# First tile's scores from unrounded rows, tokens in pairs per partition, and new orders in a cross-attention and feed-forward kernel

## What was changed

- The first tile (groups M = 0 to 3, `PLAIN = 4`): rotated fp32 queries and keys go into the stacks with two scatters a job, the keys into `kstack[1]`, and the scores are fp32 matmuls on them. Their maxima are transposed without the split on GpSimd and go into the stack as 8 rows instead of 16. Batch 0's keys still go as six parts into `kstack[0]` for the second tile.
- Tokens 2p and 2p+1 of a batch lie in partition p, instead of p and p+128: loads of x, context and positions and the stores follow this.
- The angles: both frequencies by one multiplication with a small constant tile, and the cosine's argument as pi/2 - |a|.
- Filler matmuls write to a named bank and wait until it is free; 87 instead of 67, in groups of three.
- The orders of all five engines are new. The first query rotation is on VectorE instead of GpSimd, and `ldpos` is ScalarE's first DMA.

```diff
--- before.py
+++ after.py
@@ orders, PE_ORDER (first lines)
-id.10 cT.0@0 id.4 xT.0.0@1 id.3 TR.0@2 id.4 K.0@3 id.9 Q.0.0@4 xT.0.1@5 id.9 Q.0.1@6 V.0@0 TR.1@1 id.28 B.0.1@23
-B.0.2@45 B.0.3@76 B.0.4@02 B.0.5@14 cT.1@5 B.0.6@05 K.1@2 xT.1.0@3 V.1@6 MT.0@7 Q.1.0@3 xT.2.0@2 MT.1@6 TR.2@7
-TR.3@1 cT.2@5 B.1.7@2376 K.2@5 B.2.8@4103 MT.2@7 Q.2.0@2 B.3.9@6543 PV.0@1 B.4.10@0752 MT.3@6 xT.3.0@1
...
+id.3@0 id.3@0 id.3@0 id.3@0 id.3@0 cT.0@0 id.3@1 id.3@1 id.3@1 TR.0@1 V.0@2 id.3@3 xT.0.0@3 K.0@4 xT.0.1@5 id.3@6
+id.3@6 Q.0.0@6 id.3@7 id.3@7 cT.1@7 id.3@0 Q.0.1@0 id.3@1 id.3@1 TR.2@1 id.3@3 id.3@3 TR.1@3 id.3@4 xT.1.0@4 id.3@5
+B.0.1@56 B.0.4@02 B.0.2@13 B.0.3@76 B.0.6@54 B.0.5@23 K.1@0 MT.0@4 V.1@1 Q.1.0@7 MT.1@4 xT.2.0@3 id.3@2 cT.2@2
+id.3@6 id.3@6 B.1.7@6140 B.2.8@5237 Q.2.0@6 MT.2@0 K.2@5 MT.3@3 TR.3@2 B.3.9@4710 PV.0@6 B.4.10@3254 xT.3.0@1
+B.5.11@0672 B.6.12@5341 id.3@2 id.3@2 B.7.13@2607 B.8.14@3154 MT.4@7 Q.3.0@2 MT.5@0 PV.2@7 B.9.15@3106 PV.3@2 PV.1@0
+B.10.16@1352 MT.6@7 o.0@4 id.3@0 id.3@0 B.11.17@0623 B.12.18@7514 PV.4@2 MT.7@6 aT.0@0 B.14.20@3542 W.0@6 MT.8@1
...
@@ ACT_ORDER, SP_ORDER (first lines)
-ldx.0.0 ldpos ldc.0 probe ldwq ldc.2 ldup.0 stackk.0 acT.0 sin.0 axT.0.0 wpermk aTR.0 wpermq sin.1 hi.k.0
-axT.0.1 sc.k.0.3 sc.k.0.4 hi.q.0.0 sc.q.0.0.0 sc.q.0.0.4 sc.q.0.0.3 hi.q.0.1 exptab sc.q.0.1.5 sc.q.0.1.2 aV.0
...
+ldpos ldx.0.0 ldwq stackk.0 ldc.2 probe acT.0 sin.0 aTR.0 wpermk wpermq axT.0.0 sin.1 axT.0.1 sc.k.0.6 sc.q.0.0.6
+hi.k.0 sc.k.0.3 aV.0 aTR.2 lddown.2 ldvec.0 aTR.1 acT.1 hi.q.0.1 sc.q.0.1.2 axT.1.0 exptab aMT.0 sc.q.0.1.5 sc.k.0.4
...
-ldc.1 ldx.1.0 ldwkv ldx.2.0 ldx.3.0 ldx.0.1 ldwout sc.k.0.0 sc.k.0.2 sc.k.0.1 sc.q.0.0.2 sc.q.0.0.1 sc.q.0.0.5
-sc.k.0.5 ldc.3 ldvec.1 sc.q.0.1.0 lddown.3 sc.q.0.1.3 sc.q.0.1.1 sc.q.0.1.4 sM.0 ldup.1 ldexpert.1 sc.k.1.1
...
+ldc.0 ldx.0.1 ldwkv ldx.1.0 ldx.2.0 ldx.3.0 ldc.1 ldc.3 sc.k.0.7 sc.q.0.0.7 ldwout sc.q.0.1.0 sc.k.0.2 sc.q.0.1.1
+sc.k.0.0 sc.q.0.1.3 lddown.0 sM.0 sc.q.0.1.4 lddown.1 sc.k.0.5 sc.k.0.1 sM.1 sM.3 sM.2 sc.q.1.0.1 sc.q.1.0.2
...
@@ -139,10 +137,13 @@
 
         if e[0] == "B":
             return burst_units(e)
-        return [] if e[0] in ("dnb", "id") else [("dn",) + e[1:]] if e[0] == "dna" else [e]
-
-    BANK, TURN, used = {}, {}, [0] * NBANK
+        return [] if e[0] == "dnb" else [("dn",) + e[1:]] if e[0] == "dna" else [e]
+
+    BANK, TURN, FILLER, used = {}, {}, [], [0] * NBANK
     for e, banks in zip(pe_order, banks_of(PE_ORDER)):
+        if e[0] == "id":
+            FILLER.append((banks[0], used[banks[0]]))
+            continue
         for unit, bank_no in zip(units_of(e), banks, strict=True):
             BANK[unit], TURN[unit] = bank_no, used[bank_no]
...
             w, b, n = e[1], e[2], cols(e)
             taken(eng, ("K", b) if w == "k" else ("Q", b, e[3]))
+            if b == 1:
+                eng.wait_ge(k_plain if w == "k" else q_sent[0, 0], 32)
             for before in jobs_before(e):
-                eng.wait_ge(lo_ready[before], 1)
+                if parts_of(before) == 6:
+                    eng.wait_ge(lo_ready[before], 1)
             r, c, d = rotated[w], by_cos[w], by_sin[w]
             ins = eng.tensor_tensor(r[:, 0, n], c[:, 0, n], d[:, 1, n], ALU.subtract)
             ins = eng.tensor_tensor(r[:, 1, n], c[:, 1, n], d[:, 0, n], ALU.add)
@@ -344,8 +355,16 @@
         def to_stack(eng, e, waited):
 
             w, b, c = e[1], e[2], e[-1]
+            n = cols(e)
+            if c >= 6:
+                to, const, sent = (kstack[1], k_const[1], k_plain) if w == "k" else (qstack[0], q_const[0], q_sent[0, 0])
+                if (e[1:-1], "plain") not in waited:
+                    waited.add((e[1:-1], "plain"))
+                    eng.wait_ge(rotated_ready[job(e[:-1])], 1)
+                    eng.wait_ge(const, 1)
+                eng.dma_start(to[c % 2::8, :, n].bitcast(f32), rotated[w][:, c % 2, n]).then_inc(sent, 16)
+                return
             high = c < 4
-            n = cols(e)
             stacks, const = (kstack, k_const) if w == "k" else (qstack, q_const)
             at = b % len(stacks)
             copy = (0, 1, 2)[c // 2] if w == "k" else (0, 2, 1)[c // 2]
@@ -354,8 +373,9 @@
                 waited.add((e[1:-1], high))
                 eng.wait_ge((hi_ready if high else lo_ready)[job(e[:-1])], 1)
                 eng.wait_ge(const[at], 1)
-                if b >= len(stacks):
-                    eng.wait_ge(st_full, max(ST_NO[M, i] for M in range(T * NM * (b - 1)) for i in range(HG)) + 1)
+                if w == "k" and b >= 1:
+                    last = PLAIN if b == 1 else T * NM * (b - 1)
+                    eng.wait_ge(st_full, max(ST_NO[M, i] for M in range(last) for i in range(HG)) + 1)
             source = (hi if high else lo)[w]
             eng.dma_start(stacks[at][2 * copy + half::8, :, n].bitcast(f32), source[:, half, n].bitcast(f32))\
                 .then_inc(k_sent[b] if w == "k" else q_sent[b, e[3]], 16)
@@ -393,22 +413,23 @@
 
         block = stack.enter_context(nc.Block())
 
-        xv = x.rearrange("b (t p) d -> p (b t) d", p=P)
-        cv = ctx_in.rearrange("b (t p) d -> p (b t) d", p=P)
+        xv = x.rearrange("b (p t) d -> p b t d", t=T)
+        cv = ctx_in.rearrange("b (p t) d -> p b t d", t=T)
         by_rows = lambda w: w.rearrange("(k p) n -> p k n", p=P)
 
         def load(eng, e):
 
             what = e[0]
             if what == "ldpos":
-                eng.dma_start(pos_sb[:], pos.rearrange("b (t p) a -> p (b t) a", p=P)).then_inc(ld_pos, 16)
+                eng.dma_start(pos_sb[:].rearrange("p (b t) a -> p b t a", t=T), pos.rearrange("b (p t) a -> p b t a", t=T))\
+                    .then_inc(ld_pos, 16)
             elif what == "ldc":
                 b = e[1]
-                eng.dma_start(c_sb[:, T * b:T * (b + 1), :], cv[:, T * b:T * (b + 1), :]).then_inc(ld_c[b], 16)
+                eng.dma_start(c_sb[:, T * b:T * (b + 1), :], cv[:, b, :, :]).then_inc(ld_c[b], 16)
             elif what == "ldx":
                 b, p = e[1], e[2]
-                u = slice(0, 1) if (b, p) == (0, 0) else slice(1, 2) if b == 0 else slice(T * b, T * (b + 1))
-                eng.dma_start(x_sb[:, u, :], xv[:, u, :]).then_inc(ld_x[b, p], 16)
+                t = slice(p, p + 1) if b == 0 else slice(0, T)
+                eng.dma_start(x_sb[:, T * b:T * (b + 1), :][:, t, :], xv[:, b, t, :]).then_inc(ld_x[b, p], 16)
             elif what == "ldwkv":
                 eng.dma_start(wkv[:], Wkv).then_inc(ld_wkv, 16)
             elif what == "ldwq":
...
@@ -445,12 +466,16 @@
                     M = e[1]
                     b, t, m = place(M)
                     taken(sp, ("MT", M))
-                    sp.dma_start(qstack[b][MROW::Q // 2, 2 * m:2 * m + 2, tile(t)].bitcast(f32), mT[M % 2][:].bitcast(f32))\
-                        .then_inc(m_sent[M % 2], 16)
+                    if M < PLAIN:
+                        to, of = qstack[b][MROW::Q], mT_plain[M % 2][:]
+                    else:
+                        to, of = qstack[b][MROW::Q // 2], mT[M % 2][:].bitcast(f32)
+                    sp.dma_start(to[:, 2 * m:2 * m + 2, tile(t)].bitcast(f32), of).then_inc(m_sent[M % 2], 16)
                 elif what == "out":
                     u = e[1]
                     sp.wait_ge(fin_ready, NTH["fin", u])
-                    sp.dma_start(out[u // T, tile(u % T), :], x_sb[:, u, :]).then_inc(out_done, 16)
+                    sp.dma_start(out[u // T].rearrange("(p t) d -> p t d", t=T)[:, u % T, :], x_sb[:, u, :])\
+                        .then_inc(out_done, 16)
             sp.wait_ge(out_done, 16 * U)
 
         @block.gpsimd
@@ -465,6 +490,8 @@
             for e in pool_order:
                 what = e[0]
                 if what == "ident":
+                    pool.memset(freq[:, 0:1], 1.0)
+                    pool.memset(freq[:, 1:2], FREQ1)
                     pool.memset(ones[:], 1.0).then_inc(ones_ready, 1)
                     link(pool.memset(neg_half[:], -0.5))
                     link(pool.memset(ident[:], 0.0))
@@ -512,7 +539,7 @@
                 elif what == "mh":
                     M = e[1]
                     taken(pool, LAST_RD[M])
-                    if M >= 2:
+                    if M >= PLAIN + 2:
                         filled(pool, ("MT", M - 2))
                     of = mneg[M % NNEG][:]
                     high, low = (mnat[M % 2][:, :, part, :] for part in range(2))
...
@@ -596,7 +624,8 @@
                     M = e[1]
                     if M >= 2:
                         act.wait_ge(m_sent[M % 2], 16 * (M // 2))
-                    copy(("MT", M), mT[M % 2][:], bg(("MT", M))[0:4 * HG, 0:P])
+                    to = (mT_plain if M < PLAIN else mT)[M % 2]
+                    copy(("MT", M), to[:], bg(("MT", M))[0:(2 if M < PLAIN else 4) * HG, 0:P])
                 elif what == "ex":
                     M, i = e[1], e[2]
                     k = ST_NO[M, i]
@@ -657,29 +686,31 @@
```

(122 more changed lines are left out.)

90 lines of the change are left out of this document (28 added, 62 removed).

## The program it belongs to

```
def apply_axial_rope(x, pos):            # pos has 2 axes, 2 frequencies each
    ang = pos[..., :, None] * freqs
    ...
    x1, x2 = (xr[..., 0], xr[..., 1])
    out = jnp.stack([x1 * cos - x2 * sin, x1 * sin + x2 * cos], axis=-1)

# attention on layernorm(x), added to x
q = (x @ Wq).reshape(b, n, N_HEADS, HEAD_DIM)
k, v = jnp.split(ctx @ Wkv, 2, axis=-1)
q = apply_axial_rope(q, pos_map)
k = apply_axial_rope(k, ctx_pos_map)
logits = jnp.einsum('bqhd,bkhd->bhqk', q, k) * scale
w = jax.nn.softmax(logits, axis=-1)
attn = jnp.einsum('bhqk,bkhd->bqhd', w, v)
return attn.reshape(b, n, N_HEADS * HEAD_DIM) @ Wout + bout

# feed-forward on layernorm(x), added to x
routing_weights, selected_experts = jax.lax.top_k(hidden @ gate_w, 2)
h = jnp.square(jax.nn.relu(residuals @ up_w))           # 256 -> 1024
y = h @ down_w + (hidden @ expert_weight) * routing_weights.sum(-1, keepdims=True)
return (y - mu) * jax.lax.rsqrt(var + EPS) * ln_gamma + ln_beta
```

## Where the time went without the edit

| | before |
|---|---|
| time, median of three | 217.27 us (215.99 to 218.44) |
| profiled execution | 217.08 us, span 215.3 us, mean granted clock 0.954 |
| TensorE matmuls busy | 194.6 us, 90% of the span, x2387 |
| VectorE busy | 144.1 us, 67% |
| ScalarE busy | 120.0 us, 56% |
| GpSimd busy | 80.5 us, 37% |
| chain that ended last, by engine | PE 74%, SP's queue 7%, DMA 6%, ACT 4%, DVE 4% |
| costliest TensorE lines in that chain | L815 26%, L917 14%, L967 13%, L838 10% |
| identity matmuls (L864) | x67, 10.9 us |
| maxima on VectorE (L728) | x128, 80.9 us, 682 ns each |

### Profiler output for the unedited kernel

How to read it: one execution, slowest core, us unless ns; L and a number is a source line. 1 busy time by engine, 2 the same in 40 slices (tenths; PEclk the granted TensorE clock), 3 DMA queues, 4 the chain that set the end, 5 groups by cost and what they waited for, 6 DMA issues and landing times.

```text
span 215.3 us, 6094 instructions
## 1 busy us (share of the span) xinstructions
PE 194.6 (90%) x2387; PEld 161.0 (75%) x2387; DVE 144.1 (67%) x302; ACT 120.0 (56%) x275; POOL 80.5 (37%) x164
## 2 busy tenths in 40 slices
PE   4499599969989889999999999999999999999990
PEld 3498468747768677788787877787788888888880
DVE  1739477976588979877978788988553066625424
ACT  5372504858368878868947736788568504302300
POOL 6317777994653313203153133221302030625003
PEclk9999967995879999999999999999999999999997
DMA  6905730983155320000005000000000001001001
GB/s 170 312 31 130 155 107 9 259 199 111 52 151 147 105 78 6 7 4 6 3 5 135 18 29 0 29 8 5 5 5 3 3 3 49 0 0 52 0 0 49
DMA packets 15996, 13.12 MB, mean 61 GB/s; under 512 B 2912, under 2 KB 15584, under 8 KB 15968
## 3 DMA queue, kind: packets, MB, share of 16 engines
q1 hardware_dynamic: 11840, 10.04, 17.2%
q10 hardware_dynamic: 4128, 2.70, 4.6%
HBM read 5.13 MB, written 1.05 MB: 29 GB/s over the span
## 4 chain that ended last, share of the span: by engine, by line
PE 74%; SPq 7%; DMA 6%; ACT 4%; DVE 4%; issue 2%; ACTq 0%; POOL 0%; POOLq 0%
PE ps L815 26%; PE ps L917 14%; PE ps L967 13%; PE ps L838 10%; PE ps L809 6%; SPq L360 6%; PE ps L828 4%; ACT probs L607 4%; DMA qstack<-mT 3%; DMA pos_sb<-in_fside_BxSx 2%; DMA kstack<-lo_k 1%; SPq L448 1%; DVE mneg L728 1%; PE ps L864 1%; DVE ang L664 1%
## 5 line engine op out<-in xcount | busy, mean ns | idle before, releaser
L728 DVE TENSOR_REDUCE mneg<-ps 128x2 f32<-128x512 f32 x128 | 80.9, 682 | 15.7 <-PE ps L828 15.5
L607 ACT ACTIVATE probs<-ps 128x512 f32<-128x512 f32 x128 | 68.8, 595 | 18.1 <-PE ps L838 17.6
L838 PEld LDWEIGHTS ps<-qstack,kstack 32*128 32x128 f32 x512 | 33.0, 193 | 14.6 <-issue 10.2
L838 PE MATMUL ps<-qstack,kstack 32*128 32x128 f32 x512 | 40.4, 290 | 3.1 <-DMA qstack<-mT 3.1
L828 PE MATMUL ps<-kstack,qstack 32*128 32x256 f32 x256 | 34.6, 340 | 2.9 <-DMA kstack<-lo_k 2.3
L917 PE MATMUL ps<-probs,vaug 128*32 128x128 f32 x1024 | 35.5, 284 | 1.8 <-ACT probs L607 1.8
L917 PEld LDWEIGHTS ps<-probs,vaug 128*32 128x32 f32 x1024 | 27.3, 112 | 4.6 <-ACT probs L607 3.1
L519 POOL TENSOR_SCALAR mnat<-mneg 128x8 fp32r<-128x8 f32 x32 | 7.1, 221 | 60.7 <-DVE mneg L728 57.0
L967 PE MATMUL ps<-down,trig 128*128 128x256 f32 x128 | 29.3, 382 | 0.4 <-ACT probs L607 0.4
L815 PE MATMUL ps<-x2nT,up 128*128 128x256 f32 x128 | 29.4, 380 | 0.0
L967 PEld LDWEIGHTS ps<-down,trig 128*128 128x128 f32 x128 | 23.8, 190 | 4.0 <-issue 0.7
(11 more groups left out here) (98 smaller groups left out, 261.5 us busy)
## 6 DMA issues: line engine op xcount, KB each, us to landing
kstack<-hi_k SPq DMA_DIRECT2D x15, 128.0 KB, 2.9
qstack<-hi_q SPq DMA_DIRECT2D x11, 128.0 KB, 2.4
result<-x_sb SPq DMA_DIRECT2D x8, 128.0 KB, 1.8
x_sb<-in_x SPq DMA_DIRECT2D x3, 256.0 KB, 6.0
kstack<-lo_k SPq DMA_DIRECT2D x6, 128.0 KB, 2.9
down<-in_L_ffn_down_w SPq DMA_DIRECT2D x3, 256.0 KB, 4.1
qstack<-lo_q SPq DMA_DIRECT2D x6, 128.0 KB, 2.4
up<-in_L_ffn_up_w ACTq DMA_DIRECT2D x1, 512.0 KB, 8.1
```

Of the source, the lines that this page charges most:

```text
L607: act.activation(probs[M % NPROBS][:, i, :, :, :], bg(("ST", M, i))[:].rearrange("p (s t n) -> p s t n", s=2, t=T), ACT.Exp, scale=SCALE). ...
L728: emptied(dve.tensor_reduce(mneg[M % NNEG][:, i, :], bg(("S", M, i))[:].rearrange("p (s k) -> p s k", s=2), AX.X, ALU.max, negate=True), ( ...
L838: return pe.matmul(bg(("ST", M, i))[:, at:at + P], kstack[b % 2][strip(i), 2 * m + s, tile(k)], qstack[b][strip(i), 2 * m + s, tile(t)], s ...
```

## On the chip

The kernel now needs 5.2% less time.

The changed kernel takes 206.43 us (median of 4 runs, 205.65 to 209.76) against 217.76 us (215.99 to 218.44): the ratio is 0.948, 95% interval [0.940, 0.956], so 11.3 us by the medians. On a second chip it measured 205.83 against 214.98 us, ratio 0.963 [0.956, 0.970], 9.2 us.

What follows compares the result with a forecast made beforehand. TensorE, nearly always busy from about 60 us, was taken as the bound, so the score pipeline's start and the TensorE work after it set the end: 217.3 - 5 - 2 + 2 - 1, plus 0 to 1, about 211.5 us (205.5 to 216.5).

Steps and rivals of the forecast that it cites:

- the four terms of the sum: Whole kernel, from 217.3 us: 5 off for the start, 2 off for the clock, 2 added for fp32 scores, 1 off for gaps.
- the largest: Ahead of the first score: starting it sooner was to take 5 us off the total time.
- The first score starts 5 us sooner, at 20 to 21 us: Start of the kernel: without rounding, remainders and eight of twelve scatters, the first score moves from 25.60 to 20 to 21 us.
- That start is worth 5 us at the end: Start to end: the sooner first score takes 5 us off the total, less 0 to 1 us given back by later waits.
- Unrounded scores cost 1 to 3 us over the eight mixed bursts, as row strips overlap: Four tiles of fp32 scores: each mixed burst grows 0.2 to 0.4 us if row groups run side by side; 2 us counted.
- The fear that fp32 on 32 rows doesn't overlap: Fp32 scores: 96 matmuls at four times 0.12 us add up to 20 us, less what VectorE hides; about 222 us; slower 0.10.
- Filler spread over the waits keeps the clock, worth 2 us: TensorE's early waits: filler saves part of the 3 and 2.7 us lost at 28 to 34 and 50 to 60 us; 2 us.
- The clock's term: Slow-clock stretches at 28 to 34 us (0.50) and 50 to 60 us (0.73): 2 us counted as saved.
- The new orders' smaller gaps are worth 1 us: Engine orders across the kernel: smaller gaps take 1 us off the total.
- A shorter angle chain and fewer pieces in the position load help the start: Ahead of the first score: two small links fewer and fewer, longer load pieces, counted within the 5 us sooner start.

## Looking back

### Why the prediction was right, and what it had wrong

The forecast was 211.5 us (205.5 to 216.5), faster by over 1% at 0.80. The time, 206.43 us, is faster and inside the range, near its low end: 11.3 us came where about 6 had been counted. That it was inside is owed to the width of the range as well, since two of the four terms of the sum were far too small and the largest was never shown.

**The main cause.** Two parts of the change carry it, of like size: the new orders of the engines, and the first tile's scores from unrounded rows. The token layout and the angles carry nothing that shows.

- The new orders of the engines: 4 to 5 us. With the first tile's scores back on six rounded parts, as in the old kernel, and all else of the change kept, the kernel took 210.03 us against 214.98 before, with the filler in (ratio 0.979 [0.972, 0.987]). Layout and angles don't explain that: alone in the old kernel they gave 214.14 against 215.55 us (ratio 0.997 [0.992, 1.003]), and taken out of the changed one they left it at 205.16. Filler doesn't either: with 72 of the 87 identity matmuls out the changed kernel took 204.52 us. So this part is shown by elimination; no run put the old orders back, or filler out with six parts in.
- The first tile's unrounded scores: 4.2 us, from 210.03 to 205.83 us on one chip (3.5 us between the means, with the slowest of the four executions with six parts, 212.1 us, left out). This is a direct comparison, but the orders of the kernel with six parts were the new ones with the missing work put in, and orders made for it might take less.

**Through what they act.** Both keep TensorE from standing in the first 65 us: in the 40 us from the first score on it stood 3.9 us in the old kernel and 0.6 in the changed one. That acts in two ways. One is the stand itself. The other is the granted clock, which was at 0.50 in three stretches of the kernel before (28.0 to 34.9, 48.5 to 55.3, 62.2 to 65.6 us), the first two behind stands of 2.28 and 2.01 us. What the clock is worth can be estimated without any edit, from executions of the old kernel that differ only by chance: over 19 of them (the 10 longest left out) spans run from 210.1 us at 0.975 to 215.3 us at 0.954, and a line through them gives 0.64 us of span for each microsecond of full-speed work lost, span x (1 - clock) (correlation 0.76; with the 10 longest in, 0.67 us and 0.89). The old kernel loses 7.2 us of it in the mean, the changed one 1.0 (7 executions). That is 6.2 x 0.64 = 4.0 us of the 8.4 us between the mean spans (212.7 and 204.3). By this line the other 4.4 us would be there at equal clocks. The division is an estimate, not an experiment. The line's slope is known to about 0.36 to 0.92, which is 2.2 to 5.7 us; and it may overstate the clock, since an execution that stands longer both takes longer for it and runs at a lower clock. No run held the clock and changed the rest. The one attempt, 45 more identity matmuls ahead of the first score in the kernel with six parts (210.35 against 210.03 us), didn't hold it: in its trace two stretches of 3.4 us at 0.50 came all the same.

Point by point:

- *The first score starts 5 us sooner, at 20 to 21 us.* It did: 20.61 us in the first profile, 18.21 in the second, against 25.60. That it varies, with a hold on VectorE (below), was not foreseen. The 25.60 was a late one as well: in a trace of the old kernel with more filler ahead of the first score, and nothing else changed, it came at 24.05 us.
- *That start is worth 5 us at the end.* Not shown. The old kernel with the new layout and angles had its first score at 22.69 us and was no faster by the medians of one chip, and its clock fell as before. But a first score is recorded for one execution of each kernel only and moves by over 2 us between executions. In the changed kernel with six parts, the traced execution with the first score 4.0 us later (26.75 against 22.75 us) was 2.1 us longer (211.75 against 209.65 us). So a sooner start may be worth something, and how much of the 4.2 us of the unrounded scores is start and how much clock stays open.
- *Unrounded scores cost 1 to 3 us over the eight mixed bursts, as row strips overlap.* Right for those bursts, with a part left out. The first two mixed bursts, all fp32, took 30.46 - 28.49 = 1.97 us, 0.98 each, against 0.73 for one in the old kernel (38.27 to 39.00 us); the next two, with the plain scores of the second tile rounded and the transposed ones fp32, took 1.09 each (33.90 to 34.99 and 36.00 to 37.09 us). At 0.25 to 0.36 more each, that is 2 to 3 us. The six plain bursts ahead of them weren't counted: they took 4.77 us (18.21 to 22.98) against some 3.5 us rounded, waits for VectorE's maxima included (24.05 to 28.01, less about 0.5 us of transposes, in the old kernel with filler), so 1.2 more. In all 3 to 4 us. The fear that fp32 on 32 rows doesn't overlap, and the kernel ends at 222 us, was groundless: 24 matmuls in 4.77 us are 0.20 us each, where one fp32 matmul of 256 columns on 128 rows takes 0.43 (12 records, so 6 matmuls, in 2.59 us).
- *Filler spread over the waits keeps the clock, worth 2 us.* This is the step that failed, twice. The clock's term was mis-sized: some 4 us by the line above (2.2 to 5.7), not 2. I had counted two stretches, taken about a third of their 5.7 us, and missed that a third one followed. And filler was the wrong agent. The changed kernel with 72 of its 87 identity matmuls out ran at 1.00 in its profile up to the end of its matmuls, at 0.971 to 0.986 otherwise (the old kernel, with its 67: 0.954 to 0.976 in the same 19 executions), and took 204.52 us; and in the old kernel with 22 more identity matmuls ahead of the first score the stretch at 28 us was gone, and a trace showed one of 17 us from 56.5 us on instead. By this the clock came from the orders, which leave fewer and shorter stands.
- *The new orders' smaller gaps are worth 1 us.* Too little: see above, 4 to 5 us, the clock's share of it included.
- *A shorter angle chain and fewer pieces in the position load help the start.* By little, and nothing of it was seen at the end: alone in the old kernel they gave ratio 0.997. The load took 2.47 us instead of 4.60, but most of that isn't the layout, as with the old layout in the changed kernel, where it is still the first load of its queue, it took 2.9.

### What to carry to other kernels

Read the granted clock by stretches before summing the terms of a change, and price each half-clock stretch by what TensorE had to do in it; then look for the stand in front of it. Filling one stand with idle work did not reliably keep the clock; new orders that give the engine real work mostly did, with filler and without. A sooner first result is worth only what the next waits leave of it: check with a kernel that has the start alone, and read the start in several executions of each, as it can vary by as much as the effect.

### What the runs showed of the hardware that was not expected

**A memset on GpSimd held a VectorE operation of another tensor.** The normalisation `xn` (TENSOR_SCALAR, 128x256 fp32 in SBUF) takes 0.41 us. Issued at 9.24 us, just after GpSimd had begun two memsets of 128x2048, it took 3.61 us, until the second had ended; in another execution it came clear after the first and took 1.86 us. Both were issued within 0.1 us of the start of the first memset. The memsets by the timeline of GpSimd, in the first profile of the changed kernel:

```profile
9.16 3.55 POOL L501 MEMSET qstack<- 128x2048 f32 x2
```

With the memsets moved behind it, it took 0.41 us. A TENSOR_TENSOR with two inputs in SBUF kept its time beside a memset (`lo_q`, 0.42 us at 19.41 us in the old kernel, while a key stack was cleared from 18.87 to 20.67 us). The Trainium skill ("SBUF — State Buffer", section "Who interferes with whom") states that whichever issues first gets the shared pair of ports for the whole instruction and the other fully blocks, that `tensor_scalar` can be such an operation, and that a VectorE instruction with two SBUF inputs is not held by a GpSimd instruction that only writes; the traces agree, though the hold of 3.61 us lasted over both memsets and not over one. Such holds move the first score from one execution to the next. Of the 2.4 us between 18.21 and 20.61 us, 1.75 are this hold (3.61 against 1.86) and some 0.7 one ahead of it, in the angles, where `turns` (TENSOR_SCALAR, 128x32) took 1.90 us in the first profile and 1.00 in the second beside GpSimd's clearing of `vaug` and a key stack.

**The same program gets different clocks.** With the 10 longest of 29 left out, executions of the kernel before ran at 0.954 to 0.976, and 7 of the changed kernel at 0.985 to 0.999; their spans spread over 5.2 and 2.3 us. A stand of 2.02 us left the clock at 1.00 in one execution of the changed kernel, and the same wait, 1.92 us long, was followed by 3.4 us at 0.50 in another.

**Fp32 matmuls on 32 rows overlap between row strips**, as those into 32 columns do: 24 matmuls of 256 columns, 48 records of over 0.27 us each, took 4.84 us.
